# Order of two VectorE steps in an attention kernel: the maximum of the next unit's scores, and the comparison of this unit's exponentials

**Profiler page.** One profiled execution on the slowest core, in us unless ns is written; L12 is line 12 of the kernel. 1 busy time (PEld: TensorE's weight loads), 2 busy tenths in 40 slices (PEclk: granted clock), 3 DMA queues, 4 the chain that ended last, 5 costly groups with the idle time before them and its releaser, 6 DMA issues.

```text
span 1196.5 us, 22702 instructions; the slowest of 8 cores (1185.1 to 1196.5 us)
## 1 busy us (share of the span) xinstructions
PE 1070.6 (89%) x7530; PEld 736.4 (62%) x7530; DVE 918.1 (77%) x1801; ACT 758.2 (63%) x2365; POOL 649.5 (54%) x1072
## 2 busy tenths in 40 slices
PE   2957889998999999989998999899989998997898
PEld 1625556765676667656665667567656765664566
DVE  2353387888888888878887797989798877888686
ACT  1322657776777677757775778676767776763243
POOL 1112165656656576675849475856566658465210
PEclk9978889998999899999999999999999999998899
DMA  4000000000000000000000000000000000002000
GB/s 121 1 18 18 10 1 9 2 10 2 9 2 10 5 25 1 11 1 10 2 10 1 28 1 10 1 10 1 11 2 9 2 10 1 10 1 71 1 19 18
DMA packets 8033, 14.52 MB, mean 12 GB/s; under 512 B 1208, under 2 KB 3968, under 8 KB 7792
## 3 DMA queue, kind: packets, MB, share of 16 engines
q1 hardware_dynamic: 7920, 13.08, 3.4%
HBM read 6.80 MB, written 2.10 MB: 7 GB/s over the span
## 4 chain that ended last, share of the span: by engine, by line
PE 37%; DVE 30%; ACT 13%; issue 6%; POOL 5%; DVEq 0%; POOLq 0%; ACTq 0%
PE ps L1331 6%; ACT e_tok L1106 6%; DVE neg_max L1738 5%; DVE hot L1747 5%; PE ps L1292 5%; PE ps L1360 4%; DVE o_tok L1810 3%; DVE prod L1755 3%; DVE lg L1761 3%; DVE kv_part L998 2%; PE ps L1453 2%; PE ps L1440 2%; ACT v_sel L1163 2%; POOL hn L1496 2%; PE ps L1375 2%
## 5 line engine op out<-in xcount | busy, mean ns | idle before, releaser
L1106 ACT ACTIVATE e_tok<-ps,neg_max 128x128 f32<-128x128 f32 (+1 forms) x384 | 156.6, 422 | 118.5 <-DVE neg_max L1738 118.0
L1331 PE MATMUL ps<-kv_part,hot 128*128 128x256 f32 x1152 | 191.5, 310 | 0.4 <-DVE prod L1755 0.4
L1331 PEld LDWEIGHTS ps<-kv_part,hot 128*128 128x128 f32 x1152 | 158.1, 193 | 19.6 <-issue 11.2
L1747 DVE TENSOR_SCALAR hot<-ps,e_top 128x512 bf16<-128x512 f32 x192 | 137.0, 736 | 39.0 <-ACT e_blk L1043 36.9
L1292 PE MATMUL ps<-k_mean,big_a 32*128 32x256 f32 (+1 forms) x1024 | 155.1, 379 | 6.5 <-ACT e_tok L1106 5.9
L971 POOL TENSOR_TENSOR terms<-v_sel,pt 128x512 f32<-128x512 f32 x126 | 150.6, 1255 | 4.9
L1755 DVE TENSOR_TENSOR prod<-ps,qs 128x512 f32<-128x512 f32 x128 | 87.7, 685 | 77.9 <-ACT v_sel L1163 77.5
L1810 DVE TENSOR_REDUCE o_tok<-terms 128x256 f32<-128x1792 f32 (+1 forms) x64 | 141.4, 2209 | 0.4 <-POOL terms L1516 0.4
L1043 ACT ACTIVATE e_blk<-ps 128x512 f32<-128x512 f32 x192 | 115.7, 632 | 18.5 <-PE ps L1360 17.8
L1360 PE MATMUL ps<-const,e_tok 128*128 128x128 f32 x768 | 124.8, 286 | 2.0 <-ACT pv_t L1043 1.3
L1292 PEld LDWEIGHTS ps<-k_mean,big_a 32*128 32x128 f32 x1024 | 77.8, 185 | 56.1 <-issue 42.4
(11 more groups left out here) (241 smaller groups left out, 2299.4 us busy)
## 6 DMA issues: line engine op xcount, KB each, us to landing
kv_prev<-kv SPq DMA_DIRECT2D x16, 254.0 KB
w<-nsa_w SPq DMA_DIRECT2D x1, 1050.0 KB
w<-nsa_w SPq DMA_DIRECT2D x2, 525.0 KB, 3.5
kv<-x SPq DMA_DIRECT2D x2, 512.0 KB, 7.1
x_store<-v_sel SPq DMA_DIRECT2D x2, 512.0 KB, 2.6
own_prod<-moe_w SPq DMA_DIRECT2D x2, 512.0 KB, 4.8
qs<-x_store SPq DMA_DIRECT2D x2, 512.0 KB, 5.2
out<-kv SPq DMA_DIRECT2D x4, 256.0 KB, 2.1
```

Of the source, the lines that this page charges most:

```text
L1106: nc.scalar.activation(e_tok[:, s % 2, h, 0:n], score(s, h), ACT.Exp, bias=max_of(s)[:, h:h + 1], accum_out=sums[:, t, 0, a * HC + h:a * H ...
L1331: last = nc.tensor.matmul(dst, one, kv_part[:, c, part, a * HC + h, :], start=(c == 0 and part == 0), stop=(c == g and part == PARTS - 1))
L1747: nc.vector.tensor_scalar(hot0[:, c, :], x_bank(("e", u, c)), e_top[:, 0:1], None, ALU.is_ge).then_inc(hot0_ready, 1)
```

**Starting point.**

- time, median of 3 runs: 1202.8 us (1194.4, 1205.57, 1202.8)
- profiled execution, its time: 1198.37 us
- its span (slowest core): 1196.5 us
- busy share: PE, VectorE (DVE), ScalarE (ACT), GpSimd (POOL): 89%, 77%, 63%, 54%
- from 125 to 1066 us (941 us): busy PE, DVE, ACT: 883.67, 772.89, 677.71 us
- chain that ended last: PE, DVE, ACT, issue: 37%, 30%, 13%, 6%
- chain by line: e_tok L1106, neg_max L1738, hot L1747: 6%, 5%, 5%

**Computes.**

```python
sc = einsum('bhsd,bhnd->bhsn', q, kc) * scale      # kc: mean key of each block of 4 tokens, 256 blocks
pc = msoftmax(sc, cmask)                            # over the blocks that have ended
oc = einsum('bhsn,bhnd->bhsd', pc, vc)
top_idx = top_k(where(not_own, pc, -1.0), 1)[1]     # the best other block
sk, sv = the 4 keys and values of that block and of the own block
of = softmax(q . sk * scale) . sv
o  = g0 * oc + g1 * of + g2 * ow                    # ow: window of two tokens
```

**Modification.** VectorE's program takes `largest(s + 1)` ahead of the two calls of `candidates` for unit s; both are the same instructions as before, with the same waits.

```diff
--- before.py
+++ after.py
@@ -1938,10 +1938,10 @@
                         ffn = tail is not None and has_ffn(tail)
                         if q == 0 and G <= seg <= SEGS and has_ffn(seg - 2) and s <= UNITS:
                             add_to_residual(("ff2", seg - 2, 0))
+                        largest(s + 1)
                         if now:
                             candidates(s, 0)
                             candidates(s, 1)
-                        largest(s + 1)
                         if s == UNITS + 2:
                             selected_values(UNITS - 2)
                             selected_values(UNITS - 1)
```

**Forecast.** TensorE's busy time was taken to bound the gain at 57 us; some 23 us of shortened waits less about 5 us for late comparisons left 18 us, so 1202.8 - 18 = 1185 us, between 1168 and 1204 us.

**After the run.** Run time went up by 1.2%.

The kernel became slower: 1213.4 us in the median of 6 runs (1211.66 to 1214.78), against 1199.45 us for 6 runs of the kernel before (1194.4 to 1205.57). The ratio is 1.0116, with a 95% interval of 1.008 to 1.0152. The forecast was 1185 us and faster. Some executions fall into a slower state, with a lower granted clock on the cores of one die (1239.35 us and some 0.88 in one of the kernel before); all times and ratios here leave them out.

The account below looks back on a forecast made before the run.

Parts of the forecast that it names:

- The gain: TensorE's waits for pv_t and the exponentials, 29.5 us in 38 places: earlier exponentials were to cover some 23 us.
- The cost: VectorE idles some 0.5 us and comparisons end 1.2 to 1.7 us later; about 5 us set against the gain.
- VectorE idles for some 0.5 us until the scores are there: Ahead of the maximum, now first in VectorE's order: it stands some 0.5 us until TensorE completes the scores.
- should mostly be hidden: Comparisons ending at 313.7 instead of 311.96 us in the unit shown, still ahead of the one-hot matmul at 314.36.
- At most 57 us can be won: In the stretch of the units TensorE is busy 883.67 of 941 us, so at most 57 us can be won.
- The strongest way to the other side: VectorE idles 0.5 us in most units, delaying TensorE 0.2 us each: 1229 us, 1206 with the gain; slower over 1%: 0.10.

**Why the prediction was wrong.**

The prediction said 1185 us, 18 us faster; measured were 1213.4 us, 14 us slower than the 1199.45 us of the kernel before.

The main cause: taking the maximum first makes VectorE wait for scores that TensorE finishes later than the comparisons' own data are ready. VectorE stood 0.7 us before maxima in the kernel before and 85.0 us after, in 74 places, and since its program runs in one order, the comparisons, the sums and the products behind them wait with it. It costs time in the second halves of images, where a unit has two comparisons instead of one and where 55.2 of the 85.0 us lie: TensorE's idle time there rose from 16.0 to 34.1 us, and their time from 498.3 to 514.5 us; first halves took 447.1 and 447.0 us.

Two runs show it. With the first of the two comparisons put ahead of the maximum, so that it fills the wait (12.1 us left), the kernel took 1188.94 us, 1.0% less than before the change (ratio 0.985 to 0.9949), though the exponentials started as early as after the change and the last comparison still stood behind the maximum. With a maximum in second halves that reads a constant and so has nothing to wait for, and everything else in the changed order, it took 1181.66 us; that run also frees the exponentials from the maximum, so its size is not all due to VectorE. A third, with a wait for the scores added to the old order, took 1230.31 and 1231.43 us against 1195.11; it shows that standing is dear, but by another path, since there the exponentials came later as well.

Point by point:

- The gain: TensorE's waits for the exponentials and for the copy behind them, 29.5 us, were to shrink by some 23 us. The waits did shrink, to 7.4 us. But nearly all of them (27.6 us) were in first halves, and there TensorE's idle time in all only went from 43.7 to 43.3 us, since it now waited for the comparisons instead (17.8 us). With the change in first halves alone these waits fell to 9.1 us and the kernel gained 0.3%, some 4 us. A wait that was removed was counted as time won, without asking what comes late next.
- The cost: "VectorE idles for some 0.5 us until the scores are there", the lateness "should mostly be hidden", and 5 us are set against it. This is the step that failed most. The 0.5 us were read from one unit; in that same unit VectorE then stood 1.17 us, and 1.15 us (85.0 / 74) in the mean where it stood. Nor was it hidden: TensorE waited 30.9 us for comparisons instead of 0.6, and second halves lost 16 us.
- Why it was not hidden: only one deadline was checked, the matmul that makes the comparisons' result one-hot. That deadline was kept in the unit read and missed in others (TensorE waited 19.4 + 2.3 us there in all), but it wasn't even the point. When those matmuls were given the previous unit's comparisons, so that they could not wait, the time stayed at 1213.8 us, and the wait moved to the next thing that TensorE takes from VectorE, the transposes of the summed outputs (17.2 us instead of 3.9).
- "At most 57 us can be won", TensorE's idle time of 941 us, is a limit that no run here broke: with the maximum that reads a constant, TensorE was busy for 880.57 of 930 us, so what was won there came out of its idle time. But the limit says nothing of what can be lost. VectorE's 168.1 us of idle time did take up most of the new wait (85.0 us of standing, 13 us more idle time in all), and the stretch still grew by 15 us. The Trainium skill, "Perfetto Trace Analysis", section "Identifying the Most-Contended Engine", warns that TensorE's matmul busy share is not a good measure of how close it is to its roofline (its peak rate). No run here tests that.
- The strongest way to the other side was named rightly (VectorE idles in most units and holds up one-hot matmul, gather and values) and priced at 1206 us with the gain, against 1213.4 measured; slower by over 1% was given a chance of 0.10.

What is not settled: the change was not run in second halves alone. Why some 30 us of standing cost nothing in first halves, where there is one comparison, is not shown; the waits of TensorE that went there may have paid for it. And where the order with the maximum between the comparisons wins its 1.0% over the kernel before was not followed further than TensorE's idle time in second halves, 11.4 us instead of 16.0.

**What to carry to other kernels.**

When an instruction is moved up in an engine's program, compare when its operands are ready with when the operands of what it overtakes are ready, in all units: the difference is time in which the engine stands, and what is behind it can be late by as much. An engine that is 81% busy has no free 19% if its idle time is waiting inside a loop; look for work that is ready to fill the new wait (here one of the two comparisons) instead of moving the whole group. And a wait on the busiest engine, one that appears or one that goes, shows where lateness surfaces; take it away in a run before calling it the cost or the gain.

**What the runs showed that was not expected.**

Removing nearly all of a wait of 19.4 + 2.3 us on TensorE, the busiest engine, changed the time by nothing that could be measured (1213.8 against 1213.4 us), and the swap in first halves left 15.9 us of the same wait in a kernel that was 0.3% faster. The fastest order of the same work was neither of the two: the maximum between the comparisons took 1188.94 us.
